# Attention scores as one 32-row matmul per head in place of a block-diagonal K

### Which function is being tuned?

```python
q = jnp.einsum('bsc,hcd->bhsd', xn, wq)
k = jnp.einsum('btc,hcd->bhtd', yn, wk)
v = jnp.einsum('btc,hcd->bhtd', yn, wv)
a = jax.nn.softmax(jnp.einsum('bhsd,bhtd->bhst', q, k) * D ** (-0.5), axis=-1)
if causal:
    a = a * mask
o = jnp.einsum('bhst,bhtd->bhsd', a, v)
```

### What does the change do?

Keys are copied whole into a dense tile kT by one ScalarE copy; the VectorE copies and the zeroed block-diagonal tile are gone (retention keeps its own, rqd). The scores of each head are a matmul of K=32 on partitions 32*g to 32*g+31, and the four heads of a row group g share a bank, so that a bank now holds g where it held hg. The slots change too: self attention issues the scores of banks 0 and 1 together, and of banks 2 and 3 together at the place in the next slot that hg 3 had; cross attention issues all four banks in one place, and there waits for the last exponentials of the sequence before. Masks, softmax and later products are the same, with g and hg exchanged in their indices.

```diff
@@ -234,8 +234,7 @@
-        kd = [sb(f"kd{p}", [128, HG, 4, S]) for p in range(2)]
-        rqd = [kd[p][:, 0:2, :, :] for p in range(2)]
+        rqd = [sb(f"rqd{p}", [128, 2, 4, S]) for p in range(2)]
...
@@ -608,6 +607,7 @@
+        kT = [sb(f"kT{p}", [128, 512]) for p in range(2)]
...
@@ -621,7 +621,7 @@
-            "ln": 4, "lnp": 1, "x": 4, "xp": 1, "nat": 1, "t": 1, "xy": 2, "q": 1, "qe": 1, "k": 1, "ke": 2, "kx": 2, "v": 1,
+            "ln": 4, "lnp": 1, "x": 4, "xp": 1, "nat": 1, "t": 1, "xy": 2, "q": 1, "qe": 1, "k": 1, "ke": 1, "v": 1,
...
@@ -639,8 +639,8 @@
-            def k_rows(g):
-                return bK[32 * g:32 * g + 32, 0:HG * TK].rearrange("p (h t) -> p h t", h=HG)
+            def head_rows(g):
+                return slice(32 * g, 32 * g + 32)
...
@@ -685,28 +684,31 @@
                     pe.matmul(bQ[0:TK, :], keysT[0:KC, 0:TK], w["wv"][:, :], start=True, stop=True).then_inc(P["v"].sem, 1)

                 @per_batch
-                def scores(b, p, hg):
+                def scores(b, p, groups):
                     wait(pe, P["qe"], b)
                     wait(pe, P["ke"], b)
-                    wait(pe, P["kx"], b)
-                    if hg == 0:
+                    if groups[0] == 0:
                         after(pe, b, freed["bS"])
-                    wait(pe, P["exp"], b - 1, hg + 1)
-                    pe.matmul(bS[hg][:, 0:4 * TK], qT[p][:, hg * S:(hg + 1) * S], kd[p][:, hg, :, 0:TK],
-                              start=True, stop=True).then_inc(P["s"].sem, 1)
-
-                @per_batch
-                def transpose_exp(b, p, hg):
-                    if hg == 0:
+                    wait(pe, P["exp"], b - 1, groups[-1] + 1)
+                    for hg in range(HG):
+                        for g in groups:
+                            last = pe.matmul(bS[g][:, hg * TK:(hg + 1) * TK], qT[p][head_rows(g), hg * S:(hg + 1) * S],
+                                             kT[p][head_rows(g), hg * TK:(hg + 1) * TK], start=True, stop=True)
+                            if hg == HG - 1:
+                                last.then_inc(P["s"].sem, 1)
+
+                @per_batch
+                def transpose_exp(b, p, g):
+                    if g == 0:
                         after(pe, b, freed["bE"])
-                    wait(pe, P["exp"], b, hg + 1)
-                    if hg:
-                        wait(pe, P["ete"], b, hg)
+                    wait(pe, P["exp"], b, g + 1)
+                    if g:
+                        wait(pe, P["ete"], b, g)
                     else:
                         wait(pe, P["rbe"], b - 1)
                     free(pe)
-                    for g in range(4):
-                        last = pe.transpose(bE[0:TK, g * S:(g + 1) * S], E[p][:, hg, g * TK:(g + 1) * TK], ident[:, :])
+                    for hg in range(HG):
+                        last = pe.transpose(bE[0:TK, hg * S:(hg + 1) * S], E[p][:, g, hg * TK:(hg + 1) * TK], ident[:, :])
                     last.then_inc(P["et"].sem, 1)

                 @per_batch
...
@@ -719,7 +721,7 @@
-                                             ET[0:TK, hg, g * S:(g + 1) * S], start=True, stop=True)
+                                             ET[0:TK, g, hg * S:(hg + 1) * S], start=True, stop=True)
...
@@ -750,35 +752,30 @@
                     if self_attention:
                         weighted_values(*at(4))
                         transpose_exp(*at(3), 0)
-                        scores(*at(3), 3)
+                        scores(*at(3), (2, 3))
                         project_v(*at(2))
                         transpose_exp(*at(3), 1)
                         transpose_normed(*at(1))
-                        scores(*at(2), 0)
+                        scores(*at(2), (0, 1))
                         transpose_exp(*at(3), 2)
-                        scores(*at(2), 1)
                         project_k(*at(1))
                         transpose_exp(*at(3), 3)
                         project_out(*at(4))
                         project_q(*at(1))
                         transpose_reciprocals(*at(3))
-                        scores(*at(2), 2)
                         spread_reciprocals(*at(3))
                     else:
                         spread_reciprocals(*at(4))
                         weighted_values(*at(4))
                         transpose_exp(*at(3), 0)
-                        scores(*at(2), 0)
                         project_v(*at(2))
                         transpose_exp(*at(3), 1)
                         transpose_normed(*at(1))
                         project_out(*at(4))
                         transpose_exp(*at(3), 2)
-                        scores(*at(2), 1)
-                        scores(*at(2), 2)
+                        scores(*at(2), (0, 1, 2, 3))
                         transpose_exp(*at(3), 3)
                         project_k(*at(1))
-                        scores(*at(2), 3)
                         transpose_reciprocals(*at(3))
                         project_q(*at(1))
                 return slot
...
@@ -804,12 +801,10 @@
                     act.activation(qT[p][:, :], bQ[:, :], ACT.Copy, scale=AD ** -0.5).then_inc(P["qe"].sem, 1)

                 @per_batch
-                def half_of_keys(b, p):
-                    after(act, b, freed["kd"])
+                def keys(b, p):
                     wait(act, P["k"], b)
                     wait(act, P["s"], b - 2)
-                    for g in (0, 1):
-                        act.activation(kd[p][32 * g:32 * g + 32, :, g, 0:TK], k_rows(g), ACT.Copy).then_inc(P["ke"].sem, 1)
+                    act.activation(kT[p][:, 0:HG * TK], bK[:, 0:HG * TK], ACT.Copy).then_inc(P["ke"].sem, 1)

                 @per_batch
                 def values(b, p):
...
@@ -838,7 +833,7 @@
-                        half_of_keys(*at(2))
+                        keys(*at(2))
...
@@ -854,7 +849,7 @@
-                        half_of_keys(*at(1))
+                        keys(*at(1))
...
@@ -934,15 +929,6 @@
-
-                @per_batch
-                def half_of_keys(b, p):
-                    after(dve, b, freed["kd"])
-                    wait(dve, P["k"], b)
-                    wait(dve, P["s"], b - 2)
-                    free(dve)
-                    for g in (2, 3):
-                        dve.tensor_copy(kd[p][32 * g:32 * g + 32, :, g, 0:TK], k_rows(g)).then_inc(P["kx"].sem, 1)
...
@@ -977,12 +961,12 @@
-                    dve.tensor_copy(parts[:, :, 0:HG].bitcast(F32R), rden_g).then_inc(P["rd"].sem, 1)
+                    dve.tensor_copy(parts[:, :, 0:HG].bitcast(F32R), rden[:, :, :]).then_inc(P["rd"].sem, 1)
-                    dve.tensor_tensor(parts[:, :, 16:16 + HG].bitcast(F32R), rden_g, parts[:, :, 0:HG], ALU.subtract)\
+                    dve.tensor_tensor(parts[:, :, 16:16 + HG].bitcast(F32R), rden[:, :, :], parts[:, :, 0:HG], ALU.subtract)\
...
```

More of the change, by code:

```diff
@@ L653, in transpose_normed @@
                     wait(pe, P["ke"], b - 1)
-                    wait(pe, P["kx"], b - 1)
                     free(pe)
@@ L965, in exp_transposed @@
                         dve.tensor_copy(ET[0:TK, hg, :], bE[0:TK, :]).then_inc(P["ete"].sem, 1)
-                rden_g = rden[:, :, :].rearrange("p h g -> p g h")
                 @per_batch
@@ L1157, in up @@
                 def up(b, p):
-                    after(pe, b, [att["ke"], att["kx"]])
+                    after(pe, b, [att["ke"]])
                     after(pe, b - 1, [att["exp"]])
@@ L1387, in build @@
                              {"bQ": [R["rope"]], "bK": [R["silu"], R["v"]], "bO": [R["qkT"]], "bE": [R["ln"]], "bS": [R["prob"], R["oT"], R["nat"]],
-                              "kd": [R["st"]], "E": [R["av"], R["t4"]], "ET": R_ALL, "xa": [], "xo": []})
+                              "E": [R["av"], R["t4"]], "ET": R_ALL, "xa": [], "xo": []})
         mlp1 = mlp("m1", mlp_w[0], [mlp_w[0]["li3b"], xa, xo], self_att["steps"], False)
@@ L1392, in build @@
                               {"bQ": [m1["te"]], "bK": [m1["gelu"]], "bO": [], "bE": [], "bS": [m1["gelu"], m1["fin"]],
-                               "kd": [], "E": [], "ET": [], "xa": [m1["r2"]], "xo": [m1["nat"], m1["r2"]]},
+                               "E": [], "ET": [], "xa": [m1["r2"]], "xo": [m1["nat"], m1["r2"]]},
                               (x1, mlp_w[1]["li3b"], "m2"))
@@ L1720, in _ @@
             pool.memset(ctx_half[:, :], -0.5).then_inc(pool_made, 1)
-            for t in kd:
+            for t in rqd:
                 pool.memset(t[:, :, :, :], 0.0).then_inc(pool_made, 1)
```

### What did one profiled run look like?

The page is one execution under the profiler, slowest core; times in us unless marked ns, Lnnn a source line. Parts: engine busy times, 40 slices in busy tenths (PEclk is TensorE's granted clock), DMA queues, the critical chain, the costliest instruction groups (busy, mean ns, idle before and its releaser), DMA issues. The chain is left out here.

```text
span 681.3 us, 17090 instructions
## 1 busy us (share of the span) xinstructions
PE 579.5 (85%) x4326; PEld 416.1 (61%) x4327; DVE 479.7 (70%) x1502; ACT 426.7 (63%) x1715; POOL 219.7 (32%) x343
## 2 busy tenths in 40 slices
PE   5989983899999999969889999999978981088881
PEld 2445542567676767659857777777757980056661
DVE  2888884698888888866547888888773763047673
ACT  3666761888888888848548878887864760033330
POOL 3365553111111111018502221221312644515454
PEclk9999995999999999999969999999996995589996
DMA  7200186000000000000000000000000000121000
GB/s 201 89 13 12 28 277 187 1 1 2 1 0 0 0 0 0 2 1 3 1 0 1 3 1 0 0 0 0 0 1 1 2 2 23 53 65 30 18 18 9
DMA packets 17886, 17.90 MB, mean 26 GB/s; under 512 B 4862, under 2 KB 14847, under 8 KB 17675
## 3 DMA queue, kind: packets, MB, share of 16 engines
q1 hardware_dynamic: 16587, 15.19, 7.8%
q0 software_dynamic: 1248, 2.11, 0.9%
HBM read 15.19 MB, written 4.08 MB: 28 GB/s over the span
## 5 line engine op out<-in xcount | busy, mean ns | idle before, releaser
L828 ACT ACTIVATE arena<-bank,mx 128x128 f32<-128x128 f32 (+1 forms) x512 | 169.8, 356 | 43.0 <-DVE mx L951 32.8
L695 PE MATMUL bank<-kd,qT 128*128 128x512 f32 (+1 forms) x256 | 110.5, 524 | 1.9 <-DVE xin L1281 1.6
L828 ACT ACTIVATION_READ_ACCUMULATOR arena<-bank,mx 128x1 f32 x512 | 110.2, 215 | 0.0
L709 PEld LDWEIGHTS bank<-ident,arena 128*128 128x128 f32 (+1 forms) x512 | 56.7, 144 | 50.8 <-issue 50.7
L709 PE MATMUL bank<-ident,arena 128*128 128x128 f32 (+1 forms) x512 | 80.3, 279 | 5.4 <-DVE arena L965 2.4
L951 DVE TENSOR_REDUCE mx<-bank 128x4 f32<-128x512 f32 (+1 forms) x128 | 72.8, 574 | 4.9 <-PE bank L695 3.7
L1077 POOL TENSOR_TENSOR rs<-ve,mhalf 128x1 f32<-128x1 f32 x32 | 17.6, 549 | 141.6 <-DVE ve L922 137.3
L961 DVE TENSOR_TENSOR arena<-bank,later 128x512 f32<-128x512 f32 x64 | 44.1, 690 | 15.0 <-PE bank L709 13.4
L1071 POOL TENSOR_TENSOR rs<-ve,mhalf 128x1 f32<-128x1 f32 x32 | 18.0, 561 | 106.2 <-DVE ve L888 106.2
L965 DVE COPY arena<-bank 77x512 f32<-77x512 f32 x64 | 43.7, 682 | 11.0 <-PE bank L709 9.8
L945 DVE COPY kd<-bank 32x512 f32<-32x512 f32 (+1 forms) x64 | 37.6, 587 | 11.4 <-PE bank L677 9.4
(11 more groups left out here) (202 smaller groups left out, 1436.8 us busy)
## 6 DMA issues: line engine op xcount, KB each, us to landing
egu<-in_egu SPq DMA_DIRECT2D x1, 2816.0 KB, 10.9
sorted_x<-in_blank_rows SPq DMA_DIRECT2D x1, 1483.5 KB, 6.9
arena<-sorted_x SPq DMA_DIRECT2D x23, 64.5 KB, 1.8
xT<-in_xT SPq DMA_DIRECT2D x16, 64.0 KB, 1.9
edn<-in_edn SPq DMA_DIRECT2D x2, 512.0 KB, 13.0
a1li<-in_a_li SPq DMA_DIRECT2D x3, 256.0 KB, 2.9
a2li<-in_a_li SPq DMA_DIRECT2D x3, 256.0 KB, 3.7
decay<-in_decay SPq DMA_DIRECT2D x1, 512.0 KB, 5.2
```

Of the source, the lines that this page charges most:

```text
L695: pe.matmul(bS[hg][:, 0:4 * TK], qT[p][:, hg * S:(hg + 1) * S], kd[p][:, hg, :, 0:TK], start=True, stop=True).then_inc(P["s"].sem, 1)
L709: last = pe.transpose(bE[0:TK, g * S:(g + 1) * S], E[p][:, hg, g * TK:(g + 1) * TK], ident[:, :])
L828: last = act.activation(E[p][:, hg, g * TK:(g + 1) * TK], bS[hg][:, g * TK:(g + 1) * TK], ACT.Exp, bias=mx[p][:, hg, g:g + 1], accum_out=d ...
```

### How fast was the old version?

| | |
|---|---|
| measured time, 3 runs | 684.67 us (682.89 to 687.94) |
| span of the profiled execution (its time as a run was not kept) | 681.3 us |
| TensorE matmul (PE) busy | 579.5 us, 85% |
| TensorE weight load (PEld) busy | 416.1 us, 61% |
| VectorE (DVE) busy | 479.7 us, 70% |
| ScalarE (ACT) busy | 426.7 us, 63% |
| GpSimd (POOL) busy | 219.7 us, 32% |
| score matmuls (L695) busy | 110.5 us, 256 passes |
| VectorE copies into kd (L945) busy | 37.6 us, 64 copies |
| ScalarE copies into kd (L812) busy | 31.8 us, 64 copies |

### Did it help?

The kernel now needs 2.9% more time.

The changed kernel takes 710.92 us (median of 6 runs, 704.03 to 719.05), against 685.78 us (681.24 to 688.04) for the kernel before, timed beside it: a ratio of 1.029 (95% interval 1.0239 to 1.0341). Three of the six runs, at 715 to 719 us, ran at a lower granted TensorE clock than the others; the ratio leaves them out. A second measurement of the same kernel gave 705.25 us (703.73 to 706.47) and 1.0295 (1.0218 to 1.0372).

A forecast was written before the change was run, and what follows sets the result against it. The prediction took TensorE's list, together with the exponentials it waits for, to close the self-attention loop. Self attention +16 us and cross attention -8 us gave +8 to +12 us, 695 us, range 660 to 745 us.

The forecast's parts named there:

- the narrow passes of several row groups run side by side: Score matmuls: row groups overlap as column groups do, about 1.05 us for a pair of banks, 1.1 us for all four.
- The feared case of 3.9 us: Score weight loads run one by one, 32 taking 3.9 us; both loops lengthen by 1.5 to 2 us more, 745 us.
- the late scores push the fourth maximum: Self attention: fourth maximum starts about 1.9 us later; fourth exponentials, next tokens, key projection and later TensorE work follow.
- the length of VectorE's list between the third and the fourth maximum: Self attention: VectorE runs its list in order and takes 2.06 us from third to fourth maximum.
- the term for self attention: Self attention: a loss of 1.0 us a slot, +16 us over 16 slots.
- a delay of the fourth maximum of about 1.9 us a slot: Self attention: fourth maximum starts near 275.85, about 1.9 us later, because the third waits for both banks' scores.
- 0.3 us back: Self attention: some 0.3 us is regained where a score matmul delayed the spreading of reciprocals.
- "queues": Self attention: some more time comes back where queues shift, with no separate size; the loss is taken as 1.0 us a slot.
- 0.5 us was forecast: Cross attention: a gain of 0.5 us a slot, -8 us, from about 1.1 us of scores replacing up to 2.4 us.
- half of the saving: Cross attention: half of the gain is lost to waiting for the previous sequence's last exponentials, leaving 0.5 us a slot.

### Why the size of the loss was forecast wrongly

The main cause of the slower kernel is the place of the scores, not their new form. In self attention the change issues the scores of banks 2 and 3 together in the next slot, behind the weighted values and the first transposes, where only one wide matmul stood before. With the wide matmuls and all the copies kept, and only one more of these wide score matmuls moved to that place, self attention (first to 16th weighted values) grew by 20.6 us, of the 25.9 us by which the whole change lengthens it, and the kernel took 705.5 us in place of 686.6 us (1.0277). With the whole change kept, and only the scores of banks 2 and 3 moved to the end of the slot before, self attention took 3.1 us less than in the kernel before, and the kernel 676.9 us, 1.4% faster.

The forecast was +10 us (695 us), and the two profiles differ by +20.6 us. Point by point:

- That the narrow passes of several row groups run side by side was right. All 16 heads of cross attention take 1.13 us for 32 passes of 0.27 us, with 32 weight loads of 0.19 us in 0.98 us. The Trainium skill, page "TensorEngine Tiling (Array Packing)", section "Key Properties", states that different tiles can load weights and multiply in parallel; the trace agrees. The feared case of 3.9 us for weight loads one by one didn't come.
- That the late scores push the fourth maximum, the exponentials, the next tokens and the key projection was right, and so was the length of VectorE's list between the third and the fourth maximum: 2.06 us was forecast, 2.15 us measured. Taking the division (0.6 us) out of that list shortened the slot by 0.6 us, from 12.51 to 11.93 us.
- The step that failed is the size of the term for self attention: 1.0 us a slot, 16 us in all, where 25.9 us came. The forecast had a delay of the fourth maximum of about 1.9 us a slot, gave 0.3 us back for a matmul no longer ahead of the spreading of reciprocals, and then cut the rest to 1.0 us for "queues" that no row showed. The steady slot grew by 1.45 us, from 11.06 to 12.51 us. The 1.9 us were themselves too large, since their rows came from one of the last slots, in which the third maximum started 0.68 us after the weighted values. In the steady slots before it started 1.15 to 1.34 us after them, and after the change 2.79 us: about 1.5 us later. So nearly all of the real delay went into the slot. A steady slot of the kernel before, with its weighted values at 238.07:

```profile
239.22 0.69 DVE L951 TENSOR_REDUCE mx<-bank 128x4 f32<-128x512 f32 x1
...
241.37 0.66 DVE L951 TENSOR_REDUCE mx<-bank 128x4 f32<-128x512 f32 x1
```

- The drain was left out. The last four intervals between weighted values of self attention took 40.9 us before and 50.6 us after the change. Of these 9.7 us, 4 times 1.45 = 5.8 us are the steady loss; another 2.2 us come from the lower clock in the last interval (granted clock 0.72, where it was 1.00): the steps from the second transposes to the last weighted values took 8.76 us in place of 6.61 us. No run settles the rest.
- Cross attention was sized about right, 0.66 us a slot gained where 0.5 us was forecast, but by luck: half of the saving was to be lost to waiting for the last exponentials of the sequence before. In the slot shown in the section on the result these end at 461.23, and the scores start at 461.81, right behind the transposes ahead of them. TensorE's list fills the slot (119.8 of 120.4 us busy over the 13 steady intervals), and what is lost lies in small gaps: about 0.2 us a slot in which the output projection waits for the division, and some 0.1 us at a time around the narrow scores and other steps. The stage gained 6.5 us where 8 us was forecast, since its last interval grew from 8.3 to 11.1 us at the lower clock (0.66, where it was 1.00). The forecast had no term for the clock; in the two last intervals together it stands for about 5 of the 20.6 us.
- Removing the copies and narrowing the matmuls gained nothing a slot at the late place: with the copies and wide matmuls kept there, the slot was 12.29 us, without them 12.51 us. In the steady part of self attention (ten slots) VectorE's busy time fell from 96.2 of 110.6 us to 81.7 of 125.1 us, so its waiting grew from 14.4 to 43.4 us.
- The first median, 711 us, lies above the second, 705 us, because part of each self-attention slot could run at 1.2 GHz after TensorE's wait of 1.2 us (key projection 2.08 us in place of 1.16 us, in a profile of 717.3 us). Why the clock fell there, and not after the same wait in the profile of 701.9 us, stays open.

### What carries over to other kernels?

When a change regroups work, ask first when the first piece of it is ready and what stands behind that in the in-order list of the next engine: here 1.8 us less busy time of score matmuls a slot (two times 1.16 us for four times 1.02 us) was outweighed because the third maximum waited for the late scores, and the fourth stood 2.15 us behind it in VectorE's list. When a chain of waits closes around a slot, take the delay from rows of a steady slot, discount it only by slack that a row shows, and count the draining slots by themselves, with the clock in them. Halve the question by experiment: the old form in the late place and the new form in an early place told form from order in two runs.

### What was not expected of the hardware?

Weight loads of row groups overlap in proportion to the groups: a full 128x128 load came every 121 ns (8 in 0.97 us), a 32x128 load every 61 ns with two groups in turn (16 in 0.97 us), and every 31 ns with four (32 in 0.98 us).

Going from full-height matmuls to row groups seems to cost a little each time. After four transposes the narrow scores started 0.59 us from the transposes' start (227.43 to 228.02), where the wide ones had started after 0.49 us (261.26 to 261.75). The Trainium skill, page "TensorEngine Tiling (Array Packing)", section "Key Properties", says that changing the tiling mode drains the engine; 0.10 us is what it may have cost here, which no run isolates.

A wait of TensorE can cost more than its length. With the fourth maximum moved right behind the third, TensorE waited 1.82 us in each slot looked at; in one the rest ran at full clock and the slot took 12.6 us, in another the key and output projections behind the wait took 0.8 us more each, and the slot took 15.5 us. The granted clock of that stage was 0.85.
